# A gated graph network on one core: the first middle turn makes its update gate from whole weights, and a low part moves ahead of the variances

## The diff under test

The first middle turn gets functions of its own. Its tensor work makes r and the candidate in quarters as before, but the update gate with `do_Z`, from the whole dz weights, for each chunk. GpSimd's sums of dz start when T3 of that turn is whole, and the next turn waits for them to be saved. VectorE and ScalarE get the order of operations that goes with it. In the last turns the low part of r*h of chunk 1 comes after six of the eight rows of statistics, and ahead of the other two and of the variances. The counters of semaphores that go with this, and the unrolling of the turn in `turns`, are left out here.

```diff
+FIRST_DONE = ("R1", "V1", "R5", "R6", "V5", "V6")
+FIRST_KEPT = ("R1", "R5", "V1", "R6", "V5", "R7", "V6", "V7")
+FIRST_WHOLE = ("RY", "RW", "VY", "VW")
...
             def sums_of_dz():
                 pool.wait_ge(s_prep, 2 * EXCHANGE)
-                pool.wait_ge(s_D_lo, 2)
+                pool.wait_ge(s_T["T3"], 2)
                 whole, total = dz_part[3], dz_part[1]
...
                 pool.wait_ge(s_dz, 7)
-                pool.dma_start(saved_dz, both_dz).then_inc(s_dz_saved, DMA)
-                pool.wait_ge(s_dz_saved, DMA)
+                pool.dma_start(saved_dz, both_dz).then_inc(s_dz_in, DMA)
+                pool.wait_ge(s_dz_in, DMA)
...
+                def first_split_weights():
+                    pe.wait_ge(s_step, nth(g - 1, 1))
+                    pe.wait_ge(s_C_lo[1][1], g + 1)
+                    quarter(RX, "w4", 1, C_parts(1, 1)).then_inc(s_split, 1)
+                    pe.wait_ge(s_cand, nth4(g - 1, 1, 1))
+                    quarter(VX, "w5", 1, C_parts(1, 1)).then_inc(s_split, 1)
+                    pe.wait_ge(s_sums_in, DMA * (p + 1))
+                    pe.wait_ge(s_D_lo, nth_D(1, 1))
+                    quarter(RY, "w4", 5, D_parts(1)).then_inc(s_split, 1)
+                    pe.wait_ge(s_h_lo, nth(g, 1))
+                    pe.wait_ge(s_kept, nth1(FIRST_KEPT, "R1"))
+                    S_block(RZ, 1, 0, False)
+                    pe.wait_ge(s_C_lo[1][0], g + 1)
+                    quarter(RZ, "w4", 2, C_parts(1, 0), opens=False)
+                    pe.wait_ge(s_kept, nth1(FIRST_KEPT, "R5"))
+                    S_block(RY, 0, 0, False)
+                    S_block(RW, 0, 1, False).then_inc(s_S, 1)
+                    pe.wait_ge(s_C_lo[0][0], g + 1)
+                    quarter(RY, "w4", 3, C_parts(0, 0), opens=False)
+                    pe.wait_ge(s_D_lo, nth_D(1, 2))
+                    quarter(RX, "w4", 6, D_parts(2), opens=False).then_inc(s_split, 1)
+                    pe.wait_ge(s_D, 4)
+                    quarter(VY, "w5", 5, D_parts(1)).then_inc(s_split, 1)
+                    pe.wait_ge(s_kept, nth1(FIRST_KEPT, "V1"))
+                    quarter(VZ, "w5", 2, C_parts(1, 0), opens=False)
+                    pe.wait_ge(s_kept, nth1(FIRST_KEPT, "R6"))
+                    pe.wait_ge(s_D_lo, nth_D(1, 3))
+                    quarter(RX, "w4", 7, D_parts(3), opens=False).then_inc(s_R, 1)
+                    pe.wait_ge(s_kept, nth1(FIRST_KEPT, "V5"))
+                    quarter(VY, "w5", 3, C_parts(0, 0), opens=False)
+                    quarter(VX, "w5", 6, D_parts(2), opens=False).then_inc(s_split, 1)
+                    pe.wait_ge(s_kept, nth1(FIRST_KEPT, "R7"))
+                    S_block(RX, 1, 1, False).then_inc(s_S, 1)
+                    pe.wait_ge(s_D_lo, nth_D(1, 4))
+                    quarter(RX, "w4", 4, D_parts(4), opens=False).then_inc(s_R, 1)
+                    pe.wait_ge(s_kept, nth1(FIRST_KEPT, "V6"))
+                    quarter(VX, "w5", 7, D_parts(3), opens=False).then_inc(s_Va, 1)
+                    do_Z(0)
+                    pe.wait_ge(s_kept, nth1(FIRST_KEPT, "V7"))
+                    quarter(VX, "w5", 4, D_parts(4), opens=False).then_inc(s_Va, 1)
+                    do_Z(1)
+                    pe.wait_ge(s_whole, nth1(FIRST_WHOLE, "VY"))
+                    pe.wait_ge(s_whole, nth1(FIRST_WHOLE, "VW"))
+                    V_from_h(0)
+                    V_from_h(1)
...
-                    pe.wait_ge(s_dz, 7)
-                    if p:
-                        pe.wait_ge(s_dz_in, DMA * p)
+                    pe.wait_ge(s_dz_in, DMA * (p + 1))
                     quarter(VZ, "dz", 5, D_parts(1)).then_inc(s_split, 1)
...
+                def first_split_hi():
+                    act.wait_ge(s_D, 1)
+                    D_hi(1)
+                    C_hi(0, 1, Y)
+                    act.wait_ge(s_P[4], g)
+                    C_hi(1, 0, X)
+                    act.wait_ge(s_split, nth1(FIRST_DONE, "R1"))
+                    copy(RZ, RX).then_inc(s_kept, 1)
+                    act.wait_ge(s_D, 2)
+                    D_hi(2)
+                    act.wait_ge(s_split, nth1(FIRST_DONE, "R5"))
+                    copy(RW, RY).then_inc(s_kept, 1)
+                    act.wait_ge(s_D, 4)
+                    D_hi(3)
+                    D_hi(4)
+                    act.wait_ge(s_split, nth1(FIRST_DONE, "V1"))
+                    act.wait_ge(s_C_lo[0][1], nth_C(p, pos, 0, 1))
+                    copy(VZ, VX).then_inc(s_kept, 1)
...
+                def first_split_gates():
+                    def r_of(c, a):
+                        return nc.scalar.activation(gates(c)[:, a, :], slot[2 + c][:, a, :], ACT.Sigmoid,
+                                                    bias=bias[:, 1, a:a + 1])
+                    B11_hi()
+                    act.wait_ge(s_prep, EXCHANGE * (g + 2))
+                    act.wait_ge(s_split, nth1(FIRST_DONE, "R6"))
+                    copy(kept_R6, RX).then_inc(s_kept, 1)
+                    act.wait_ge(s_split, nth1(FIRST_DONE, "V5"))
+                    copy(VW, VY).then_inc(s_kept, 1)
+                    act.wait_ge(s_whole, nth1(FIRST_WHOLE, "RY"))
+                    r_of(0, 0)
+                    act.wait_ge(s_R, nth(g, 0))
+                    copy(kept_R7, RX).then_inc(s_kept, 1)
+                    act.wait_ge(s_split, nth1(FIRST_DONE, "V6"))
+                    copy(kept_V(0), VX).then_inc(s_kept, 1)
+                    act.wait_ge(s_whole, nth1(FIRST_WHOLE, "RW"))
+                    r_of(0, 1).then_inc(s_r, 1)
+                    act.wait_ge(s_R, nth(g, 1))
+                    r_of(1, 0)
+                    r_of(1, 1).then_inc(s_r, 1)
+                    act.wait_ge(s_Va, nth(g, 0))
+                    copy(kept_V(1), VX).then_inc(s_kept, 1)
+                    T1_T2_hi()
+                    act.wait_ge(s_Z, nth(g, 0))
+                    rh_hi(0)
+                    z(0)
+                    B21_B22_hi()
+                    act.wait_ge(s_Z, nth(g, 1))
+                    rh_hi(1)
+                    z(1)
+                    for c in range(CHUNKS):
+                        act.wait_ge(s_V, nth(g, c))
+                        for a in range(DT):
+                            candidate(c, a).then_inc(s_cand, 1)
...
+                def first_split_turn():
+                    dve.wait_ge(s_C12, g)
+                    sub(D_whole(1), Y, held_5).then_inc(s_D, 1)
+                    dve.wait_ge(s_D, 1)
+                    sub(D_whole(2), Z, D_whole(1)).then_inc(s_D, 1)
+                    D_lo(1)
+                    h_lo(1)
+                    C_lo(1, 0, X)
+                    dve.wait_ge(s_D, 2)
+                    sub(D_whole(4), X, D_whole(2)).then_inc(s_D, 1)
+                    sub(D_whole(3), D_whole(2), held_5).then_inc(s_D, 1)
+                    D_lo(2)
+                    C_lo(0, 1, Y)
+                    dve.wait_ge(s_D, 4)
+                    D_lo(3)
+                    D_lo(4)
+                    sums_of_nodes()
+                    node_operand_lo("B11", natural(0, 0, fresh))
+                    dve.wait_ge(s_kept, nth1(FIRST_KEPT, "R6"))
+                    add(RY, RY, kept_R6).then_inc(s_whole, 1)
+                    dve.wait_ge(s_kept, nth1(FIRST_KEPT, "R7"))
+                    add(RW, RW, kept_R7).then_inc(s_whole, 1)
+                    dve.wait_ge(s_kept, nth1(FIRST_KEPT, "V6"))
+                    add(VY, VY, kept_V(0)).then_inc(s_whole, 1)
+                    rh(0)
+                    dve.wait_ge(s_kept, nth1(FIRST_KEPT, "V7"))
+                    add(VW, VW, kept_V(1)).then_inc(s_whole, 1)
+                    rh(1)
+                    node_operand_lo("T1", by_feature(held_1))
+                    node_operand_lo("T2", by_feature(held_2))
+                    T3_sum()
+                    rh_lo(0)
+                    node_operand_lo("B21", natural(1, 0, fresh))
+                    node_operand_lo("B22", natural(1, 1, fresh))
+                    rh_lo(1)
+                    update(g, i, 0)
...
                     if pos == POS - 1:
                         residual(n)
                         dve.wait_ge(s_res, nth(n, 1))
-                        statistics(x_res, range(KT))
-                        variances(n, range(KT), KT * n)
+                        statistics(x_res, range(KT - 2))
+                        rh_lo(1)
+                        statistics(x_res, range(KT - 2, KT))
                     if pos == 0:
                         dve.wait_ge(s_res, nth(n, 1))
                         statistics(x_res, range(KT))
-                    rh_lo(1)
-                    if pos == 0:
-                        variances(n, range(KT), KT * n)
+                        rh_lo(1)
+                    variances(n, range(KT), KT * n)
                     update(g, i, 0)
                 else:
```

(48 more changed lines are left out.)

## What the kernel has to compute

```python
for _ in range(3):                         # T = 3 steps, 8 samples x of 1024 x 256
    a_in  = einsum('nm,bmd->bnd', adj, h)  # the same adj twice, so one product serves both halves
    a_out = einsum('nm,bmd->bnd', adj, h)
    av = concatenate([a_in, a_out], -1)
    z = sigmoid(lin(av, w3) + lin(h, u3))
    r = sigmoid(lin(av, w4) + lin(h, u3))
    hv = tanh(lin(av, w5) + lin(r * h, u5))
    h = (1 - z) * h + z * hv
out = layernorm(x + h)                     # over the 256 features
```

## The kernel as it stood

| what | before |
|---|---|
| time, median of 3 | 1128.78 us (1128.29 to 1129.38) |
| profiled execution: time, span | 1128.55 us, 1126.8 us |
| TensorE (PE) busy | 1104.4 us, 98% |
| VectorE (DVE) busy | 952.7 us, 85% |
| ScalarE (ACT) busy | 629.2 us, 56% |
| GpSimd (POOL) busy | 82.0 us, 7% |
| mean granted TensorE clock | 0.993 |
| TensorE waits for GpSimd's dz_sums | 4.3 us, once |
| TensorE waits for VectorE's agg before L827 | 1.9 us, 3 times |
| GpSimd's sums of dz, first to last operation | 93.71 to 101.88 us |

### Profiler output for the unedited kernel

The page is one execution under the profiler, slowest core; times in us unless marked ns, Lnnn a source line. Parts: engine busy times, 40 slices in busy tenths (PEclk is TensorE's granted clock), DMA queues, the critical chain, the costliest instruction groups (busy, mean ns, idle before and its releaser), DMA issues.

```text
span 1126.8 us, 14504 instructions
## 1 busy us (share of the span) xinstructions
PE 1104.4 (98%) x5001; PEld 916.8 (81%) x5001; DVE 952.7 (85%) x1308; ACT 629.2 (56%) x1051; POOL 82.0 (7%) x111
## 2 busy tenths in 40 slices
PE   9998999999999999999999999999999999999995
PEld 8986888888788888888878888888878888888884
DVE  6997888888768889898787888988977789889877
ACT  6654575664444756656434566566544465665732
POOL 1002000000303000000031100000021300000004
PEclk9998999999999999999999999999999999999998
DMA  9573646637566565275754852744756647446552
GB/s 302 203 260 114 186 150 187 184 120 219 198 215 215 167 198 179 94 248 190 203 175 145 280 176 91 248 152 119 245 166 197 219 165 243 152 128 191 178 155 75
DMA packets 114365, 206.53 MB, mean 183 GB/s; under 512 B 10214, under 2 KB 28144, under 8 KB 113648
## 3 DMA queue, kind: packets, MB, share of 16 engines
q1 hardware_dynamic: 111376, 195.86, 54.7%
q0 software_dynamic: 2640, 9.44, 2.3%
q10 hardware_dynamic: 272, 0.26, 0.1%
HBM read 156.77 MB, written 16.25 MB: 154 GB/s over the span
## 4 chain that ended last, share of the span: by engine, by line
PE 90%; DVE 7%; issue 1%; ACT 1%; POOL 1%; DMA 1%; SPq 0%; POOLq 0%; DVEq 0%; ACTq 0%
PE slot L638 37%; PE slot L655 20%; PE slot L628 12%; PE slot L669 7%; PE slot L827 6%; PE slot L905 4%; PE slot L694 2%; DVE stats L1446 1%; DVE node_tiles L1298 1%; DVE x_res L1301 1%; DMA h_nodes<-in_adj_dram 1%; DVE agg L1298 1%; DVE adj_ops L1298 0%; DVE adj_sums L1298 0%; PE slot L710 0%
## 5 line engine op out<-in xcount | busy, mean ns | idle before, releaser
L638 PE MATMUL slot<-adj_ops,node_tiles 128*128 128x512 f32 x1380 | 320.6, 389 | 0.0
L638 PEld LDWEIGHTS slot<-adj_ops,node_tiles 128*128 128x128 f32 x1380 | 259.0, 188 | 54.1 <-DVE held L1301 0.4
L638 PE MATMUL slot<-adj_sums,node_tiles 128*128 128x512 f32 x552 | 128.9, 389 | 0.0
L638 PEld LDWEIGHTS slot<-adj_sums,node_tiles 128*128 128x128 f32 x552 | 103.6, 188 | 21.5
L957 ACT ACTIVATE node_tiles<-held 128x512 fp32r<-128x512 f32 x92 | 55.9, 627 | 70.9 <-PE slot L638 36.7
L957 ACT ACTIVATE held<-slot 128x512 f32<-128x512 f32 x69 | 41.3, 599 | 82.1 <-DVE node_tiles L1298 47.3
L669 PE MATMUL slot<-node_tiles,u3T_hi 128*128 128x512 f32 x256 | 86.7, 390 | 0.1
L1050 ACT ACTIVATE rbuf<-slot,bias 128x512 f32<-128x512 f32 x96 | 61.0, 686 | 45.6 <-PE slot L827 27.8
L827 PE MATMUL slot<-agg,u5T_hi 128*128 128x512 f32 x240 | 78.5, 391 | 1.9 <-DVE agg L1298 1.9
L655 PE MATMUL slot<-adj_ops,weight_sums 128*128 128x512 f32 x288 | 79.4, 394 | 0.2 <-DVE adj_ops L1298 0.2
L563 POOL TENSOR_TENSOR rstd<-var_eps,minus_half 128x8 f32<-128x8 f32 (+1 forms) x8 | 13.9, 1733 | 879.9 <-DVE var_eps L1465 879.9
(11 more groups left out here) (190 smaller groups left out, 2257.8 us busy)
## 6 DMA issues: line engine op xcount, KB each, us to landing
adj_ops<-saved_A SPq DMA_DIRECT2D x45, 2048.0 KB, 9.8
adj_ops<-saved_S SPq DMA_DIRECT2D x32, 1024.0 KB, 6.1
h_nodes<-rbuf SPq DMA_DIRECT2D x368, 64.0 KB, 5.2
x_in<-in_x_dram SPq DMA_DIRECT2D x7, 1024.0 KB, 7.7
hT<-x_res SPq DMA_DIRECT2D x112, 64.0 KB, 2.0
x_res<-in_x_dram SPq DMA_DIRECT2D x7, 1024.0 KB, 5.7
out_dram<-x_res POOLq DMA_DIRECT2D x7, 1024.0 KB, 10.2
saved_A<-adj_ops SPq DMA_DIRECT2D x2, 2048.0 KB, 14.8
```

Of the source, the lines that this page charges most:

```text
L638: last = nc.tensor.matmul(ps, node[:, low, cols], mov[:, k, :], start=not adds and k == n == 0, stop=k == KC - 1 and n == 2, skip_group_ch ...
```

## Expected

The tensor engine (98% busy) was taken as the bound. Gains of 6.3 and 2.4 us make 8.7 us, less 0.8 us for new short waits, giving 1120.9 us, 8 times in 10 between 1119.3 and 1123.8 us.

## Timing with the edit

New time over old: 1.0045, so close to no change.

The changed kernel takes 1133.28 us (1132.73 to 1134.49), the kernel before beside it 1128.54 us: a ratio of 1.0045, 95% interval 1.0035 to 1.0055. It is slower by 4.7 us, where 7.6 us faster was forecast.

A forecast was written before the change was run, and what follows sets the result against it.

The forecast's parts named there:

- The wait for GpSimd's sums of dz and the slow clock behind it: First middle turn: 4.5 us wait and 2.5 us slow clock go, less 0.7 us for 3 matmuls: 6.3 us gained.
- 0.8 us for such a wait: First middle turn: allowance for new short waits, as GpSimd's late sums run beside VectorE's low parts; 0.8 us lost.
- The low part ahead of the variances: Last turn of each pair but the last: wait before second half's r*h product goes, 3 x 0.8 = 2.4 us gained.
- the wait "goes": Same last turns: TensorE's extra 0.8 us before the second half's r*h product disappears, three times, 2.4 us.
- The way to a slower time that was named: First middle turn: copies stop TensorE over 6 us, clock falls again, second gain fails too: about 1131 us; slower 0.02.

The follow-up runs named there:

- the kernel before with the second part alone: Kernel before, with only the low part of r*h of chunk 1 moved after six rows of statistics and the variances behind it: 1136.68 us, ratio 1.0061.

## Review

### Why the prediction was wrong

The main cause of the slower time is the wait that the later variances set off in the next turn: the store of the finished sample ends later, and VectorE and TensorE stand behind it. Moving them behind the low part of r*h of chunk 1 saved 2.85 us in the last turns (position 5) of three pairs and cost 9.74 us in the first turns (position 0) of the pairs that follow them. With that move alone undone, the changed kernel took 1126.7 us instead of 1133.3; with that move alone made, the kernel before took 1136.7 us instead of 1128.9.

Point by point:

- **The wait for GpSimd's sums of dz and the slow clock behind it, 6.3 us gained for 3 more matmuls: right in kind.** The first middle turn fell by 4.96 us, from 52.32 to 47.36. Most of what is missing is a new wait near its end, a step of 1.33 instead of 0.23 us before the second half's product of r*h. VectorE makes the low part for it beside the sums in their new place; its two operations took 1.80 us there and 1.28 in the kernel before, without the sums. No run took the sums away from there to test this. The prediction had set aside 0.8 us for such a wait.
- **The low part ahead of the variances, 2.4 us gained: right in those turns, 2.85 us.** Together the two gains measured 7.8 us, and the prediction had 7.9 (8.7 less 0.8 for new waits); that they agree so well is in part luck, since the first came out smaller than forecast and the second larger. The step that failed is the one behind it: that with the low part first the wait "goes", and nothing comes in its place. The variances were taken for work that nobody waits for. They begin a chain: GpSimd's normalisation (7.8 us), the store of the finished sample (9.7 us), the release of its tile, and VectorE's transposes of the next x into that tile, ahead of operands that TensorE needs. The trace of the kernel before showed it: VectorE waited up to 1.78 us for the release in the first turn of a pair. In every kernel measured in which these transposes keep their place, TensorE waits as long as VectorE does there, less 1.9 us, or not at all where VectorE waits for less. The change made VectorE's wait 4.54 us, so TensorE waited 2.65, and once the granted clock was 0.66 over the next 5 us, 1.7 us more. With the store of the finished samples cut to a quarter of its bytes, which freed the tile some 1.6 us earlier, TensorE's wait fell to 1.05 us and the time to 1126.5 us.
- **The faster turn itself was part of the loss.** The tile became free 2.75 us later into the next turn; 0.97 us of that is only that the last turn is shorter, while the chain through the store is not.
- **The loop was left out of the sum: 2.69 us lost.** Giving the first middle turn code of its own moved the loop of ScalarE, VectorE and SyncE by one turn. Where it jumps back, ScalarE now stands 3.37 and 2.67 us with nothing to wait for, just ahead of a copy that TensorE needs. At the old place ScalarE shows no such gap (it waits 1.45 and 1.56 us for a product of TensorE's), VectorE's is under 2 us, and TensorE doesn't wait. With this shift alone in the kernel before, the time was 1131.2 us instead of 1128.9, and the same two turns were 2.3 us longer.
- **The way to a slower time that was named** (new copies stopping TensorE for over 6 us in the first middle turn) did not come about: the new wait in that turn costs 1.1 us, and the clock stays at 1.00.

Two explanations fell on the way. That GpSimd's slower normalisation (7.82 instead of 6.24 us) costs by holding up VectorE: with the shorter store it was as slow (7.85 us), and the turns got shorter all the same. It counts only as a piece of the chain to the release. And that it is enough to take VectorE's wait out of the line: with the transposes placed behind TensorE's operands the time was 1132.7 us, since the next load into the tile came later and the residual behind it held TensorE for 1.27 and 0.81 us instead.

As a sum: -4.96 - 2.85 + 9.74 + 2.69 = +4.6 us, the growth of the span from 1126.8 to 1131.4 us.

What the gap at the jump consists of, no run here takes apart. Between ScalarE's branch and the late copy the DMA queue for instructions (q14) moved two packets of 8 KB at each of the two jumps of the changed kernel, and none in 5.6 us behind the branch at which the loop is left, where ScalarE has no such gap. In the kernel before, three such packets stand behind each jump at its old place. The Trainium skill ("Runtime: NRT & Kernel Launch", Instruction fetch mechanics) says that a taken branch to code outside the window that has been fetched stalls the engine until it is fetched. The trace agrees as far as it goes: packets of instructions stand at the jump, and gaps of 2.2 to 4.3 us on ScalarE came with its new place; whose instructions the packets hold it doesn't say.

### What to carry to other kernels

Work "that nobody waits for" is followed to the end before it is moved: here to the normalisation, the store, the tile and the next writer of that tile. An idle gap on an engine that isn't the bottleneck is a gauge of such a chain: VectorE already waited 1.78 us at a release where TensorE could bear 1.9, and a shorter turn ahead of it alone uses up the rest. And a special case taken out of a loop moves the jump of every engine that runs the loop, so look at what stands right behind the new place.

### What the runs showed of the hardware that was not expected

- The granted clock fell behind some waits of TensorE and not behind others of nearly the same length: after waits of 2.65, 2.55, 2.53, 2.35 and 2.09 us it was 0.66 over the next 5 us, after 2.60 and 2.21 us it was 1.00. In the changed kernel the fall cost 1.7 us. The runs of the kernel before with the second part alone spread with their mean granted clock, from 1132.68 us at 0.992 to 1139.18 us at 0.987.
- A store of a quarter of the bytes ended little earlier: GpSimd's three waits for it were 7.31, 7.03 and 6.47 us instead of 8.76, 8.40 and 8.79.
- The loop's jump stopped ScalarE for 2.2 to 4.3 us at one place, and not visibly at another, one turn earlier, where it waited for TensorE in any case.
